# The add of the two rope products moves from GpSimd to VectorE in the query, key and value stage

### What does this kernel compute?

```python
h = h + _L1_attn_ref(_layernorm(h), W_Q, W_K, W_V, W_O)

def _apply_rope(x, cos, sin):
    d2 = x.shape[-1] // 2
    x1, x2 = (x[..., :d2], x[..., d2:])
    x_flip = jnp.concatenate([-x2, x1], axis=-1)
    return x * cos + x_flip * sin

Q, K, V = (proj(W_Q), proj(W_K), proj(W_V))   # 256 -> 16 heads of 16
Q = _apply_rope(Q, cos, sin)
K = _apply_rope(K, cos, sin)
```

### Which lines change?

GpSimd's function `add` and its calls are taken out. VectorE does the same addition, right behind the six products of the pair, after a wait for them (`turned`). `added` is raised by VectorE now.

```diff
@@ GpSimd
-            def add(k):
-                pool.wait_ge(turned, k + 3)
-                nc.gpsimd.tensor_tensor(qkv[:, bass.ds(2 * k, 2), 0:2 * D], straight[:, :, :], crossed[:, :, :],
-                                        ALU.add).then_inc(added, 1)
-
             root(0)
             root(1)
             root(2)
             with pool.Fori(0, PAIRS - 3) as k:
                 root(k + 3)
-                add(k)
-            add(PAIRS - 3)
-            add(PAIRS - 2)
@@ VectorE, rotate(k, b)
                     last = nc.vector.tensor_tensor(x[:, :, hd:DH], p[:, :, 0:hd],
                                                    over(sin[:, s, hd:DH], 1, 2 * AH), ALU.mult)
                 last.then_inc(turned, 1)
+                dve.wait_ge(turned, k + 3)
+                nc.vector.tensor_tensor(qkv[:, bass.ds(2 * k, 2), 0:2 * D], straight[:, :, :], crossed[:, :, :],
+                                        ALU.add).then_inc(added, 1)
```

### Where does the old version spend its time?

How to read it: one execution, slowest core, us unless ns; L and a number is a source line. 1 busy time by engine, 2 the same in 40 slices (tenths; PEclk the granted TensorE clock), 3 DMA queues, 4 the chain that set the end, 5 groups by cost and what they waited for, 6 DMA issues and landing times. The chain is left out here.

```text
span 2401.6 us, 42241 instructions
## 1 busy us (share of the span) xinstructions
PE 2074.5 (86%) x13616; PEld 1726.7 (72%) x13616; DVE 1839.9 (77%) x4164; ACT 1028.5 (43%) x1843; POOL 895.8 (37%) x1213
## 2 busy tenths in 40 slices
PE   6985888987659999999999999977979999956776
PEld 4653776766559999999999999976756666634443
DVE  4873999999367888889999998777845565637997
ACT  1111333332223555555556655311134454426776
POOL 1455999996337100000000000364454344304554
PEclk9996999999559999999999999978969999978998
DMA  2114000000122445447777776230000000010000
GB/s 62 53 44 188 0 0 0 0 0 1 46 73 104 129 141 157 142 126 204 210 215 212 211 212 196 59 92 14 1 2 3 2 2 1 2 58 9 20 21 21
DMA packets 81779, 182.02 MB, mean 76 GB/s; under 512 B 11598, under 2 KB 48527, under 8 KB 80288
## 3 DMA queue, kind: packets, MB, share of 16 engines
q1 hardware_dynamic: 64544, 153.62, 21.1%
q0 software_dynamic: 6272, 16.85, 2.2%
q10 hardware_dynamic: 10880, 10.49, 1.3%
HBM read 147.02 MB, written 33.64 MB: 75 GB/s over the span
## 5 line engine op out<-in xcount | busy, mean ns | idle before, releaser
L1258 PE MATMUL ex_ps_up<-ex_xThigh,ex_highrouted 128*128 128x256 f32 x1280 | 366.4, 286 | 0.5
L1258 PE MATMUL ex_ps_up<-ex_xThigh,ex_lowrouted 128*128 128x256 f32 x1280 | 360.2, 281 | 0.0
L1258 PE MATMUL ex_ps_up<-ex_xTlow,ex_highrouted 128*128 128x256 f32 x1280 | 360.0, 281 | 0.0
L1229 POOL DMA_INDIRECT xn<-ys_dram,place x66 | 65.2, 988 | 761.0 <-DMA ys_dram<-ex_yrow 741.2
L1258 PEld LDWEIGHTS ex_ps_up<-ex_xThigh,ex_highrouted 128*128 128x128 f32 x1280 | 240.9, 188 | 7.6 <-issue 7.6
L1258 PEld LDWEIGHTS ex_ps_up<-ex_xTlow,ex_highrouted 128*128 128x128 f32 x1280 | 241.1, 188 | 0.0
L1258 PEld LDWEIGHTS ex_ps_up<-ex_xThigh,ex_lowrouted 128*128 128x128 f32 x1280 | 240.9, 188 | 0.0
L1315 ACT ACTIVATE ex_th<-ex_glc 128x256 f32<-128x256 f32 (+1 forms) x228 | 94.4, 414 | 267.5 <-DVE ex_glc L1374 267.5
L2059 DVE CUSTOM_DVE_ANT_0 at_ps_s<-at_ps_s,at_later_key 128x258 f32<-128x258 f32 (+1 forms) x512 | 168.5, 387 | 42.3 <-PE at_ps_s L1901 41.2
L1354 DVE TENSOR_TENSOR ex_lowrouted<-shared_w,ex_highrouted 128x1024 fp32r<-128x1024 f32 x160 | 194.8, 1217 | 0.0
L519 POOL TENSOR_TENSOR rec_nrm<-rec_ss,rec_half 128x65 f32<-128x65 f32 x16 | 172.7, 10792 | 15.0 <-DVE rec_ss L703 15.0
(11 more groups left out here) (303 smaller groups left out, 5375.5 us busy)
## 6 DMA issues: line engine op xcount, KB each, us to landing
shared_w<-experts_dram SPq DMA_DIRECT2D x160, 512.0 KB, 3.9
ex_wt<-experts_dram SPq DMA_DIRECT2D x40, 520.0 KB, 3.8
xs_dram<-rec_zero_rows SPq DMA_DIRECT2D x10, 1024.0 KB, 12.2
ex_xrow<-xs_dram SPq DMA_DIRECT2D x40, 256.0 KB, 3.4
ys_dram<-ex_yrow ACTq DMA_DIRECT2D x40, 256.0 KB, 4.2
ex_b<-experts_b_dram SPq DMA_DIRECT2D x41, 128.0 KB, 3.5
tok_xa<-tok_x_dram SPq DMA_DIRECT2D x16, 260.0 KB
tok_xr<-tok_xr_dram SPq DMA_DIRECT2D x16, 256.0 KB, 2.7
```

Source lines behind the costliest of these rows:

```text
L1229: pool.indirect_dma_start(out=routed[0:n, t % RING, k, :], out_offset=None, in_=ys, in_offset=bass.IndirectOffsetOnAxis(ap=place[k][0:n, t ...
L1258: last = nc.tensor.matmul(ps_up[h % 2][:, w, k, 0:t.cols], w13[part][t.kind][:, h, c, w, k, :], xT[x_part][t.b][:, c, 0:t.cols], start=c = ...
```

### How fast was the old version?

| | |
|---|---|
| median of 3 runs | 2406.76 us (2405.14 to 2411.92) |
| the profiled execution's own time, its span | 2403.32 us, 2401.6 us |
| granted clock, mean of the span | 0.923 |
| busy share: TensorE, VectorE, ScalarE, GpSimd | 86%, 77%, 43%, 37% |
| the stage that the change touches | about 1629 to 1742 us of the span |
| GpSimd's adds (L1527) | 16, of 2348 ns each (median) |
| granted clock from 1640 to 1740 us | 1.00 |

### What was expected?

VectorE was taken to set the stage's pace, TensorE close behind. Turns falling from 6.23 to 5.64 us, 13 times, save 7.7 us at most; 7.3 us kept gives 2399.5 us, range 2395 to 2405 us.

### Did it help?

Run time stayed within half a per cent, down by 0.47%.

The changed kernel takes 2392.97 us, median of 10 runs (2389.42 to 2405.17); the kernel before took 2405.95 us beside it, median of 10 (2399.09 to 2413.11). The ratio is 0.9953, with a 95% interval of 0.9935 to 0.9971: 7 to 16 us faster. The profiled execution has a span of 2390.6 us against 2401.6 us.

A forecast was written before the change was run, and what follows sets the result against it.

The forecast's parts named there:

- The two engines shut each other out: In the loop, VectorE's normalising pair and GpSimd's add exclude each other; the change removes 2.0 us a turn from VectorE.
- The add's price and who bears it: VectorE takes over the 128x1024 add at 1.4 us; its turn of about 5.6 us stays within TensorE's 5.64 us.
- The strongest counter-case: Normalising pair stays at 2.78 us, VectorE's turn grows 1.4 us, kernel about 2427 us; chance of slower 0.06.
- The stage: The loop's turns lose 13 x (6.23 - 5.64) = 7.7 us at most, 7.3 us kept; its end is TensorE's own work.
- The total: Whole kernel at 2399.5 us, 0.3% faster, range 2395 to 2405 us; chance 0.5 of over 0.3% faster.

### Why was the prediction right on the mechanism and wrong on the total?

**The cause.** The kernel is faster because GpSimd's add of 2.35 us no longer holds up VectorE's normalising pair. The pair takes 0.73 us in place of 2.78 us, VectorE's turn is no longer the longest, and TensorE, which had waited at 13 of the turns, runs without a gap: a turn goes from 6.23 to 5.62 us and the stage from 101.5 to 94.3 us. That this is the cause, and not the smaller load on GpSimd or the missing hand-over, is shown by the add left on GpSimd and only moved in time: the pair took 0.73 us, a turn 5.62 us and the kernel 2396.3 us. The two buffers that this move needs left the stage at 101.5 us when they were put in alone.

**The two engines shut each other out: right.** It was read from two rows, the pair at 0.73 us without and 2.78 us beside GpSimd's add. With GpSimd's add put back beside the one on VectorE, it held for VectorE's add too: that took 3.35 us beside GpSimd's and 1.23 us alone, and the pair, now clear of GpSimd, took 0.72 us. The Trainium skill has such a rule in SBUF — State Buffer, Who interferes with whom: a VectorE instruction in a two-port mode and a GpSimd instruction exclude each other, and so do a VectorE instruction with two SBUF inputs and a GpSimd instruction that reads SBUF. The one that issues second waits for all of the other, by the same section, and a VectorE instruction with at most one SBUF input outside the two-port modes doesn't contend. The traces agree in their times: the pair and the add are held for about 2.1 us, the products out of PSUM keep their 0.69 and 0.41 us beside a GpSimd add. Which mode or port the pair used, no trace here shows.

**The add's price and who bears it: right.** It was put at 1.22 us, from a subtraction of the same size, and at 0.15 us of waiting, for which no row had been given; it measured 1.23 and 0.15 us. By the formula of the Trainium skill, VectorE: DVE Perf Modes, section on the TRN2 errata, an fp32 `tensor_tensor` of 1024 takes (1024 + 151) / 0.96 = 1224 ns, an estimate that the trace's 1225 ns bears out. In a kernel with no add on any engine the turn was 5.62 us as well, so TensorE sets the pace and the add is hidden. It is hidden with little to spare: VectorE's waits for TensorE fell from 27.8 us without the add to 6.8 us with it.

**The strongest counter-case, that the pair is slow in the loop for a reason of its own and the kernel goes to 2427 us, fell.** The pair took 0.72 to 0.74 us in every kernel in which no GpSimd add lay beside it, also where GpSimd still did the add at another moment, and up to 2.86 us where one did.

**The stage: right in the sum, with some luck.** The forecast was 13 turns times 0.59 us, 7.7 us at most, of which 7.3 us were kept because VectorE's turn might come out as long as TensorE's. The stage gave 7.2 us, but not in that way. VectorE's turn did not limit: the turns gave all of 7.9 us. The end of the stage, which the forecast left as it was, took 0.6 us more, because the granted clock fell to 0.50 in its last eight transposes in that profile (1.76 us in place of 1.06 us).

**The total: the step that failed.** The forecast took the stage's saving off a median of three runs and left all other stages at the same time, without saying so; its range allowed about 5 us to either side. The kernel took 2392.97 us, 6.5 us less than the forecast of 2399.5 us. Of these 0.8 us are the starting value (2406.76 us from three runs, 2405.95 us from ten), and nearly 6 us lie outside the stage, where the forecast put nothing. The other stages do not stay the same: the work behind the stage took between 654 and 664 us in seven profiles with the same instructions there, longest, 662 and 664 us, where the granted clock was 0.88 and not 0.89 to 0.90, and the kernel before alone spread from 2396.9 to 2416.9 us over 45 runs. Part of the miss was the chance of these executions: timed again, the changed kernel took 2395.48 us, 9.6 us less than the kernel before beside it.

**What stays open.** At equal granted clock the gain is 9.0 us (8.0 to 10.0), and the stage accounts for 7.2 to 7.4 us. A further 0.3 us is the line's own doing, since a shorter stretch at full clock lowers the mean (7.2 x 0.08 / 2400 = 0.0002, at 1.4 us for 0.001). The last 1 to 2 us could come from the mean clock being a rough measure of when the half-clock stretches fall, or from a real effect of the earlier start on the attention; no run here tells these apart. It need not be an effect of the change: by the same reckoning the kernel with two buffers alone, whose stage is as long as before, gains 2.0 us.

### What carries over to other kernels?

A VectorE instruction whose time in a loop is several times its time elsewhere is worth setting beside GpSimd's instructions of the same moment: here 2.0 us of each 2.78 us pair were a wait that the profile counted as VectorE's busy time, and so VectorE looked full at 24.59 of 25 us. Moving the add to the busier engine helped because it made that engine's turn shorter; leaving it on GpSimd and moving it beside instructions that read PSUM helped as much. A saving that is small against the spread from one execution to the next (here 7 us against 20 us) needs many runs, and a range for the time must hold that spread as well as the saving.

### What did the runs show that was not expected?

The time of one and the same one-core kernel spread over 20 us (45 runs, 2396.9 to 2416.9 us), and most of that goes with the granted clock: the mean went from 0.927 down to 0.917, and at about 1.4 us for 0.001 that is 14 us. The work of the later stages stretches: the same 4290 matmuls behind the stage kept TensorE busy for 531.2 us in one profile and 543.6 us in another.

Of the two instructions of a pair only one was held. In the kernel before, the lines of the pair's tile give each instruction by itself (shortest, median and longest in ns):

```profile
L1627 DVE TENSOR_SCALAR pj_xp<-H,pj_mv,pj_rstd x34: 400/409/2464, 1629.4 to 1725.1; 128x256 f32 x28, 128x256 f32<-128x256 f32 x6
```

The median is the free time, the longest is six times that: the first of the two starts ahead of GpSimd's add and runs through, and the second waits for the add's end. So the order of start decides who waits, turn by turn. With two buffers for the products and the add where it was, one pair of the loop got both of its instructions in ahead of the add, which started 0.62 us behind the pair's start, and took 0.73 us; the next, with the add 0.28 us behind, took 2.78 us. The statistics behind the first pair, which read one SBUF tile, ran beside that add and kept their 0.74 us:

```profile
1649.94 0.73 DVE L1628 TENSOR_SCALAR pj_xp<-H,pj_mv,pj_rstd 128x256 f32 x2
1650.56 2.35 POOL L1527 TENSOR_TENSOR qkv<-pj_straight,pj_crossed 128x1024 f32 x1 [1.98 <-DVE pj_crossed L1644]
1650.59 0.74 DVE L1617 BATCH_NORM_STATS2 pj_stats<-H 128x6 f32 x2
...
1655.06 2.78 DVE L1628 TENSOR_SCALAR pj_xp<-H,pj_mv,pj_rstd 128x256 f32 x2
1655.34 2.35 POOL L1527 TENSOR_TENSOR qkv<-pj_straight,pj_crossed 128x1024 f32 x1 [1.50 <-DVE pj_crossed L1644]
```
